# GpSimd squares the degree, two chunks' norm steps are joined, and VectorE's last stretch is reordered

## The chip, the cores and the metric

The kernel runs on one core of a Trainium2 chip. Times are device microseconds (us) of one execution; lower is better. Each engine (TensorE, VectorE, ScalarE, GpSimd, SyncE) works through its own stream of instructions in order and waits on semaphores for the others.

## What is computed

Two graph layers over N = 2048 nodes with 64 features, each added to its input and normalised over the features. In the first, neighbours are weighted by 0.5 to the power of their rank, counted from the end of a row of the adjacency matrix; the second is the part that the change touches:

```python
deg = jnp.clip(jnp.sum(adj, axis=1, keepdims=True) + 1.0, 1.0, None)
h_neigh = (adj @ X + X) / deg
z = jnp.concatenate([X, h_neigh], axis=1) @ W + b
out = jax.nn.relu(z)
norm = jnp.linalg.norm(out, axis=1, keepdims=True)
return out / jnp.maximum(norm, L2_EPS)          # L2_EPS = 1e-12
...
x = _layernorm(x + _L1_gnn_ref(x, adj, L1_gnn_W, L1_gnn_b), axis=-1)
```

The kernel does not divide by the degree. It keeps `deg * z`, whose direction is the same, and so the lower bound of the squared norm is `1e-24 * deg * deg`.

## The kernel before

The nodes lie in 16 tiles of 128 rows (partitions). The matrix is loaded, transposed and ranked until about 72 us, with TensorE adding up the first layer; then TensorE adds up the second layer, `adj @ ysp` (line 1049), tile by tile until 97 us. What follows the sums of a tile is done in five chunks of tiles, `BATCHES = ((0, 4), (4, 8), (8, 12), (12, 14), (14, 16))`, numbered 0 to 4: `agg_done` says that the sums of a chunk are complete, and chunks 0 to 4 complete in that order.

For a chunk k the steps are small functions, and the lines at the end of VectorE's block call them in an order written by hand; nothing else sets the order. On VectorE: `clip(k)` (L694, degree from PSUM, at least 1), `total(k)` (L698, sum of three parts from PSUM), `limit(k)` (L703, the bound `1e-24 * degree * degree`), `add_u(k)` (L709), `norm_stats(k)` (L527, mean and squared spread by tile, two tiles per instruction), `mean_square(k)`, `add_spread(k)`, `clamp(k)` (L719, L724, L730: the squared norm, and its maximum with the bound), `centre(k)` (L744), `scale(k)` (L753), `shift_mean(k)` (L739), `add_x1(k)` (L758), `spread_stats(k)` (L527 again) and `output(k)` (L771). `need(k, name)` waits until that step of VectorE itself has finished.

Between these steps stand other engines. ScalarE multiplies `u1` by the degree (`weigh_u`, L463, released by `clip`, wanted by `add_u`), does the `relu` (L468, released by `add_u`, wanted by `norm_stats`), scales chunks 1, 3 and 4 (`shift_scale`, L473, released by `shift_mean`), and writes the outputs of chunks 0 and 1 (L479). GpSimd raises the squared norm of chunks 0 to 3 to the power -0.5 (`norm_power`, L359, released by `clamp`, wanted by `scale` or `shift_mean`) and, behind `spread_stats`, forms the variance (L364) and its power -0.5 (L367, `spread_power`). Chunk 4 takes its roots from ScalarE and refines them on VectorE (L784 to L856), so that its chain of small steps closes the kernel. SyncE stores chunks in the order 0, 1, 2, 4, 3 (L308).

GpSimd's queue at the end, in order, is `norm_power(0)`, `norm_power(1)`, `spread_power(0)`, `norm_power(2)`, `spread_power(1)`, `norm_power(3)`, `spread_power(2)`, `spread_power(3)`.

Of the kernel before, what the change touches and what calls it, by code (L numbers as in the profile page):

```python
# [5 lines left out]
P = 128  # L6
N, D = 2048, 64
# [59 lines left out]
def build(nc, x, adj, w0, b0, w1, b1, out):  # L67
    with ExitStack() as ctx:
        def sb(name, shape, dt):
            return ctx.enter_context(nc.sbuf_tensor(name, shape, dt))  # L70
# [4 lines left out]
        def sem(name):  # L75
            return ctx.enter_context(nc.semaphore(name))
# [30 lines left out]
        degree = sb("degree", [P, NB], F32)  # L107
        bound = sb("bound", [P, NB], F32)
        square = sb("square", [P, NB], F32)
        power = sb("power", [P, RT], F32)  # L110
        own = sb("own", [P, NB], F32)
        eps = sb("eps", [P, 1], F32)
        root = sb("root", [P, 2, NB], F32)
# [57 lines left out]
        weighted = [sem(f"weighted{k}") for k in range(len(BATCHES))]  # L171
        z_ready = [sem(f"z_ready{k}") for k in range(len(BATCHES))]
        relued = [sem(f"relued{k}") for k in range(len(BATCHES))]
        clamped = [sem(f"clamped{k}") for k in range(len(BATCHES))]
        norm_ready = [sem(f"norm_ready{k}") for k in range(len(BATCHES))]
        shift_ready = [sem(f"shift_ready{k}") for k in range(len(BATCHES))]
# [41 lines left out]
        def batch(k):  # L218
            return slice(*BATCHES[k])

        def size(k):
            return BATCHES[k][1] - BATCHES[k][0]

        def rows(q):
            return slice(q * RT, q * RT + RT)
# [85 lines left out]
        @block.gpsimd  # L311
        def _(pool):
            nc.gpsimd.memset(ident32[:], 0.0).then_inc(zeroed, 1)
            nc.gpsimd.memset(ident16[:], 0.0).then_inc(zeroed, 1)
            nc.gpsimd.memset(suffix[:], -float(EXP1)).then_inc(zeroed, 1)
            nc.gpsimd.memset(rest[:], -float(EXP1)).then_inc(zeroed, 1)

            def select(t, op, fill, s=1):
                return nc.gpsimd.affine_select(out=t[:, :], in_=t[:, :], compare_op=op, fill=fill, base=0,
                                               pattern=[[-s, P]], channel_multiplier=s)  # L320
            pool.wait_ge(zeroed, 4)
            select(ident32, ALU.not_equal, 1.0).then_inc(ident32_ready, 1)
# [12 lines left out]

            def bare(r, h):
                pool.wait_ge(ranked, RT * (r - 2) + RT - h)
                n = slice(h * CH, (h + 1) * CH)
                nc.gpsimd.tensor_scalar(nat[:, r - 2, n], whole(units.index((TILE, r)))[:, n], UNIT, -(UNIT + N), ALU.mult,  # L339
                                        ALU.add).then_inc(nat_ready, 1)  # L340

            def add_diagonal(q):
                for b in range(RT * q, RT * q + RT):
                    if q == 3 and b % RT >= 2:
                        pool.wait_ge(adj3_ready, b % RT - 1)
                    else:
                        pool.wait_ge(cnt_done[q % 2], min(step(q, RT * q) + 2, (q // 2 + 1) * NB))
                    d = adj_block(q, b, b % RT)
                    nc.gpsimd.tensor_tensor(d, d, ident16[:, :], ALU.add).then_inc(diag_ready, 1)  # L349

            for r in (2, 3):
                for h in range(RT - 1, -1, -1):
                    bare(r, h)
            for q in range(Q):
                add_diagonal(q)

            def norm_power(k):
                pool.wait_ge(clamped[k], 1)
                nc.gpsimd.tensor_tensor(small[:, 3, batch(k)], square[:, batch(k)], power[:, 0:size(k)],  # L359
                                        ALU.pow).then_inc(norm_ready[k], 1)  # L360

            def spread_power(k):
                pool.wait_ge(spread_ready[k], size(k) // 2)
                nc.gpsimd.tensor_scalar(small[:, 0, batch(k)], stats[:, 0, batch(k), 2], 1.0 / D, LN_EPS, ALU.mult,  # L364
                                        ALU.add).then_inc(variance_ready[k], 1)
                pool.wait_ge(variance_ready[k], 1)
                nc.gpsimd.tensor_tensor(small[:, 1, batch(k)], small[:, 0, batch(k)], power[:, 0:size(k)],  # L367
                                        ALU.pow).then_inc(root_ready[k], 1)

            norm_power(0)  # L370
            norm_power(1)
            spread_power(0)
            norm_power(2)
            spread_power(1)
            norm_power(3)
            spread_power(2)
            spread_power(3)
# [131 lines left out]
        def _(dve):  # L509
# [167 lines left out]
            def need(k, name):  # L677
                dve.wait_ge(chain, made[k, name])
# [19 lines left out]
                done(nc.vector.reduce_sum(t0[:, batch(k), :], sums(k)[:, :, 0:PD].rearrange("p t (k d) -> p t d k", k=PARTS),  # L698
                                          AX_X), k, "total")

            def limit(k):
                dve.wait_ge(degree_ready[k], 1)
                done(nc.vector.scalar_tensor_tensor(out=bound[:, batch(k)], in0=degree[:, batch(k)], scalar=SS_MIN,  # L703
                                                    in1=degree[:, batch(k)], op0=ALU.mult, op1=ALU.mult), k, "limit")

            def add_u(k):
                need(k, "total")
                dve.wait_ge(weighted[k], size(k))
# [6 lines left out]
                    done(stat, k, "norm_stats")  # L715

            def mean_square(k):
                need(k, "norm_stats")
                done(nc.vector.scalar_tensor_tensor(out=square[:, batch(k)], in0=stats[:, 1, batch(k), 1], scalar=float(D),  # L719
                                                    in1=stats[:, 1, batch(k), 1], op0=ALU.mult, op1=ALU.mult), k, "mean_square")  # L720

            def add_spread(k):
                need(k, "mean_square")
                done(nc.vector.tensor_tensor(square[:, batch(k)], square[:, batch(k)], stats[:, 1, batch(k), 2], ALU.add),  # L724
                     k, "add_spread")

            def clamp(k):
                need(k, "add_spread")
                need(k, "limit")
                nc.vector.tensor_tensor(square[:, batch(k)], square[:, batch(k)], bound[:, batch(k)],  # L730
                                        ALU.max).then_inc(clamped[k], 1)

            def shift_mean(k):
                need(k, "norm_stats")
                if k in LAST:
                    need(k, "norm_inverse")
                else:
                    dve.wait_ge(norm_ready[k], 1)
# [8 lines left out]
            def scale(k):  # L747
                need(k, "centre")
                if k in LAST:
                    need(k, "norm_inverse")  # L750
                else:
                    dve.wait_ge(norm_ready[k], 1)
# [108 lines left out]

            clip(0)
            total(0)
            limit(0)
            clip(1)
            total(1)
            add_u(0)
            add_u(1)
            limit(1)
            norm_stats(0)  # L870
            norm_stats(1)
            mean_square(0)
            mean_square(1)
            add_spread(0)
            add_spread(1)
            clamp(0)
            clamp(1)
            centre(0)
            clip(2)
            total(2)  # L880
# [1 line left out]
            add_u(2)  # L882
            add_x1(0)
            shift_mean(1)
            limit(2)
            spread_stats(0)
            total(3)
            clip(3)
            norm_stats(2)
            limit(3)  # L890
            mean_square(2)
            add_x1(1)
            add_spread(2)
            add_u(3)
            clamp(2)
            spread_stats(1)
            centre(2)
            clip(4)
            total(4)
            limit(4)  # L900
            norm_stats(3)
            add_u(4)
            mean_square(3)
            scale(2)
            add_spread(3)
            norm_stats(4)
            clamp(3)
            mean_square(4)
            add_x1(2)
            add_spread(4)  # L910
            product(4)
            clamp(4)
# [276 lines left out]
```

## Time and profile before

| | us |
|---|---|
| median of 2 runs | 108.48 (108.17 to 108.78) |
| the profiled execution, whole | 108.12 |
| its span, first to last instruction | 106.1 |

| engine | busy us | share of the span | instructions |
|---|---|---|---|
| TensorE (PE) | 90.1 | 85% | 894 |
| VectorE (DVE) | 71.3 | 67% | 190 |
| ScalarE (ACT) | 57.2 | 54% | 133 |
| GpSimd (POOL) | 25.3 | 24% | 52 |

The profile is that of one execution. The shares are means over stages with different limits, so the end of the kernel is read from rows with times: the chain of work that ended last, and the timeline, in which each row has an instruction's start, its duration, its engine and line, what it writes and reads, and in brackets how long the engine was idle ahead of it and what released it. On VectorE the next instruction can start a little before the end that a row gives, so starts are what count. L numbers are lines of the kernel before.

### The profile page before, as it was taken

To read this page: it belongs to the slowest core of one execution; us is meant where nothing else is said; L and a number is where in the kernel's file an instruction comes from. 1 tells how busy PE (TensorE), PEld (TensorE's weight loads), DVE (VectorE), ACT (ScalarE), POOL (GpSimd) and SP (SyncE) were. 2 spreads that over 40 slices of the span, in tenths; PEclk is the share of its full clock that TensorE was granted. 3 is DMA by queue.
4 is the path that set the end of the run, shared out by engine and by line. 5 is a ranking of instruction groups with operands and counts; after the bars stand their busy time and mean duration, and the time that the engine had idled before them with its cause. 6 is when DMAs were issued, how large, how long until landed. Compare 5 with 4: busy or idle time off the path is not lost.

```text
span 106.1 us, 2446 instructions
## 1 busy us (share of the span) xinstructions
PE 90.1 (85%) x894; PEld 73.1 (69%) x894; DVE 71.3 (67%) x190; ACT 57.2 (54%) x133; POOL 25.3 (24%) x52
## 2 busy tenths in 40 slices
PE   5938799999999989996999969999999999995000
PEld 2316458778767757775788848889989999994000
DVE  2223563444559989999389994148994439999991
ACT  0503767455863546753678867981132218479650
POOL 6300000000002242399207310001000000466870
PEclk9999999999999999999999999999999999999755
DMA  2999999999999999998897392000000000000224
GB/s 47 284 316 364 355 337 321 384 422 387 388 417 387 364 327 384 375 188 168 285 350 158 69 176 51 6 0 0 0 6 0 0 0 6 0 0 4 51 57 91
DMA packets 22139, 19.98 MB, mean 188 GB/s; under 512 B 12656, under 2 KB 16752, under 8 KB 21872
## 3 DMA queue, kind: packets, MB, share of 16 engines
q1 hardware_dynamic: 21968, 19.79, 61.2%
q8 instruction: 7, 0.11, 0.4%
q14 instruction: 4, 0.03, 0.1%
q10 hardware_dynamic: 160, 0.03, 0.1%
HBM read 17.47 MB, written 0.52 MB: 169 GB/s over the span
## 4 chain that ended last, share of the span: by engine, by line
PE 41%; DMA 26%; DVE 23%; issue 4%; SPq 2%; POOL 1%; DVEq 0%
DMA stage<-in_adj_dram 22%; PE acc L1009 8%; PE acc L1049 7%; PE cnt L1049 5%; PE cnt L996 5%; PE cnt L998 5%; PE tmp L976 4%; DMA adjT<-nat 4%; PE tmp L1037 3%; DVE stats L527 3%; DVE t L698 3%; DVE adjT L657 3%; DVE stage L594 2%; DVE nat L583 2%; DVE xs L643 1%
## 5 line engine op out<-in xcount | busy, mean ns | idle before, releaser
L404 ACT ACTIVATE wts<-cnt 128x512 int16<-128x512 f32 (+1 forms) x64 | 34.3, 544 | 24.4 <-PE cnt L998 24.2
L1009 PE MATMUL acc<-sup,wts 128*128 128x192 bf16 x224 | 28.2, 246 | 1.1 <-DVE t L546 0.9
L657 DVE COPY adjT<-tmp 128x1024 bf16<-128x1024 bf16 x22 | 15.1, 685 | 13.8 <-PE tmp L976 13.8
L1009 PEld LDWEIGHTS acc<-sup,wts 128*128 128x128 bf16 x224 | 19.4, 98 | 6.3 <-ACT wts L404 1.0
L998 PE MATMUL cnt<-adjT,suffix 128*128 128x512 bf16 (+1 forms) x64 | 22.5, 352 | 0.9 <-DVE adjT L657 0.9
L996 PE MATMUL cnt<-adjT,rest 128*128 128x512 bf16 (+1 forms) x60 | 21.2, 353 | 1.5 <-DMA adjT<-nat 0.9
L976 PEld LDWEIGHTS tmp<-ident,stage 128*128 128x128 bf16 x176 | 11.4, 98 | 7.2 <-DMA stage<-in_adj_dram 1.8
L339 POOL TENSOR_SCALAR nat<-stage 128x512 bf16<-128x512 f32 x8 | 6.9, 871 | 37.4 <-DVE stage L594 37.4
L976 PE MATMUL tmp<-ident,stage 128*128 128x128 bf16 x176 | 13.4, 219 | 2.1 <-DMA stage<-in_adj_dram 2.0
L1049 PE MATMUL acc<-ysp,adjT 128*128 128x194 bf16 x128 | 11.8, 247 | 0.0
L349 POOL TENSOR_TENSOR adjT<-adjT,ident 128x128 bf16<-128x128 bf16 x16 | 6.9, 460 | 17.8 <-DVE adjT L601 12.6
L1049 PEld LDWEIGHTS acc<-ysp,adjT 128*128 128x128 bf16 x128 | 10.8, 98 | 0.3
L594 DVE TENSOR_TENSOR_SCAN stage<-stage,minus 128x512 int16<-128x512 f32 x8 | 10.1, 1264 | 0.0
L359 POOL TENSOR_TENSOR small<-square,power 128x4 f32<-128x4 f32 (+1 forms) x4 | 4.2, 1057 | 19.8 <-DVE square L730 19.8
L996 PEld LDWEIGHTS cnt<-adjT,rest 128*128 128x128 bf16 x60 | 5.9, 98 | 3.2 <-ACT wts L404 1.7
L998 PEld LDWEIGHTS cnt<-adjT,suffix 128*128 128x128 bf16 x64 | 6.3, 98 | 1.1 <-issue 1.0
L463 ACT ACTIVATE u<-u,degree 128x64 f32<-128x64 f32 x16 | 4.3, 336 | 4.8 <-DVE degree L694 4.7
L1049 PE MATMUL cnt<-ysp,adjT 128*128 128x194 bf16 x64 | 6.0, 247 | 0.0
L527 DVE BATCH_NORM_STATS2 stats<-t 128x6 f32<-128x128 f32 x23 | 5.7, 286 | 0.1
L1049 PE MATMUL tmp<-ysp,adjT 128*128 128x194 bf16 x64 | 5.5, 247 | 0.0
L565 DVE TENSOR_TENSOR left<-tmp,ysp 128x256 f32<-128x256 f32 x4 | 1.7, 423 | 5.5 <-ACT ysp L415 5.5
L1049 PEld LDWEIGHTS cnt<-ysp,adjT 128*128 128x128 bf16 x64 | 5.4, 98 | 0.0
(112 smaller groups left out, 112.2 us busy)
## 6 DMA issues: line engine op xcount, KB each, us to landing
stage<-in_adj_dram SPq DMA_DIRECT2D x10, 1024.0 KB, 9.9
stage<-in_adj_dram SPq DMA_DIRECT2D x12, 512.0 KB, 8.8
xs<-in_x_dram SPq DMA_DIRECT2D x2, 256.0 KB, 5.9
out_dram<-xs SPq DMA_DIRECT2D x3, 128.0 KB, 2.0
out_dram<-xs SPq DMA_DIRECT2D x2, 64.0 KB, 1.7
wd<-in_L_gnn_W_dram SPq DMA_DIRECT2D x4, 16.0 KB, 7.3
adjT<-nat SPq DMA_TRANSPOSE x3, 9.5
wd<-in_L_gnn_weight_dram ACTq DMA_DIRECT2D x2, 16.0 KB, 5.3
```

Source lines behind the costliest of these rows:

```text
L339: nc.gpsimd.tensor_scalar(nat[:, r - 2, n], whole(units.index((TILE, r)))[:, n], UNIT, -(UNIT + N), ALU.mult, ALU.add).then_inc(nat_ready, 1)
L349: nc.gpsimd.tensor_tensor(d, d, ident16[:, :], ALU.add).then_inc(diag_ready, 1)
L404: nc.scalar.activation(wts[:, c, n % WRING, 0:w].bitcast(I16), cnt[:, c, 0:w], ACT.Relu).then_inc(w_ready[c], 1)
L463: nc.scalar.activation(u1[:, t, :], u1[:, t, :], ACT.Copy, scale=degree[:, t:t + 1]).then_inc(weighted[k], 1)
L527: yield nc.vector.bn_stats(stats[:, k, t:t + 2, :].rearrange("p s c -> p (s c)"), data[:, t:t + 2, :].rearrange("p t d -> p d t"))
L594: nc.vector.tensor_tensor_scan(out=low[:, first:last][:, ::-1], data0=whole(u)[:, first:last][:, ::-1], data1=minus[:, 0:1].to_broadcast([ ...
L657: nc.vector.tensor_copy(adjT[:, q, bp // 2, :, bp % 2 * 2:bp % 2 * 2 + 2, :], bank.bitcast(BF16).rearrange("p (r k n) -> p r k n", r=RT, k ...
L976: last = nc.tensor.transpose(bank[:, (2 * r + k) * P:(2 * r + k + 1) * P], halves[:, r, 2 * j0 + 1:2 * (j0 + P):2], ident16[:, :])
L996: nc.tensor.matmul(total, rest[:, :], block_of(q, b + 1), start=False, stop=False, skip_group_check=True)
L998: nc.tensor.matmul(total, suffix[:, :], block_of(q, b), start=(b == NB - 1), stop=True, skip_group_check=True).then_inc(cnt_done[c], 1)
L1009: last = nc.tensor.matmul(acc[:, c * RT + r, 0:PD], wts[:, c, n % WRING, r * P:(r + 1) * P], sup[:, b, :], start=(b == NB - 1 and r % 2 == ...
L1049: last = nc.tensor.matmul(agg[g][:, r, 0:PD + 2], adj_block(g, b, r), ysp[:, b, 0:PD + 2], start=first, stop=(b == NB - 1), skip_group_che ...
```

## The change

Four things change, all in the steps behind the second layer's sums.

1. `limit(k)` leaves VectorE. GpSimd makes `degree * degree` (`square_degree`), and `clamp` becomes one instruction that multiplies this by 1e-24 and takes the maximum with the squared norm; it waits for GpSimd's product besides its own engine's step.
2. `mean_square`, `add_spread`, `clamp` and `norm_power` of chunks 0 and 1 are joined: one instruction over eight tiles each, in place of two over four.
3. VectorE's hand-written order around chunks 2 to 4 is another: `norm_stats(2)` ahead of `clip(3)`, `centre(2)` and `clamp(2)` ahead of `add_x1(1)`, `scale(2)` ahead of `norm_stats(3)`, and `add_x1(2)` ahead of `add_spread(3)`.
4. GpSimd's queue holds the four new products.

```diff
-        power = sb("power", [P, RT], F32)
+        power = sb("power", [P, 2 * RT], F32)
...
+        def joined(k):
+            return slice(BATCHES[0][0], BATCHES[1][1]) if k == 0 else batch(k)
+
+        def with_it(k):
+            return (0, 1) if k == 0 else (k,)
+
+        def leader(k):
+            return 0 if k == 1 else k
...
+            def square_degree(k):
+                for j in with_it(k):
+                    pool.wait_ge(degree_ready[j], 1)
+                nc.gpsimd.tensor_tensor(bound[:, joined(k)], degree[:, joined(k)], degree[:, joined(k)],
+                                        ALU.mult).then_inc(degree_squared[k], 1)
+
             def norm_power(k):
                 pool.wait_ge(clamped[k], 1)
-                nc.gpsimd.tensor_tensor(small[:, 3, batch(k)], square[:, batch(k)], power[:, 0:size(k)],
+                v = joined(k)
+                nc.gpsimd.tensor_tensor(small[:, 3, v], square[:, v], power[:, 0:v.stop - v.start],
                                         ALU.pow).then_inc(norm_ready[k], 1)
...
             def clamp(k):
                 need(k, "add_spread")
-                need(k, "limit")
-                nc.vector.tensor_tensor(square[:, batch(k)], square[:, batch(k)], bound[:, batch(k)],
-                                        ALU.max).then_inc(clamped[k], 1)
+                dve.wait_ge(degree_squared[k], 1)
+                v = joined(k)
+                nc.vector.scalar_tensor_tensor(out=square[:, v], in0=bound[:, v], scalar=SS_MIN, in1=square[:, v],
+                                               op0=ALU.mult, op1=ALU.max).then_inc(clamped[k], 1)
```

`mean_square` and `add_spread` take `joined(k)` for `batch(k)` in the same way, the first with a `need` for both chunks' statistics; `scale` and `shift_mean` wait for `norm_ready[leader(k)]`.

VectorE from the first statistics of the norm (`BN_STATS`, `norm_stats(0)`) to `scale(0)`, the `TENSOR_TENSOR` that waits for `norm_ready0`. Before:

```order
L527 BN_STATS stats<-t 128x6 [waits relued0]
L527 BN_STATS stats<-t 128x6
L527 BN_STATS stats<-t 128x6 [waits relued1]
L527 BN_STATS stats<-t 128x6
L719 SCALAR_TENSOR_TENSOR square<-stats 128x4 [waits chain] x2
L724 TENSOR_TENSOR square<-square,stats 128x4 [waits chain] x2
L730 TENSOR_TENSOR square<-square,bound 128x4 [waits chain] x2
L744 SCALAR_TENSOR_TENSOR t<-stats,t 128x256 [waits chain]
L694 TENSOR_SCALAR degree<-acc 128x4 [waits agg_done]
L698 TENSOR_REDUCE t<-acc 128x256 [waits agg_done]
L753 TENSOR_TENSOR t<-t,small 128x256 [waits norm_ready0,chain]
```

The same place in the changed kernel:

```order
L547 BN_STATS stats<-t 128x6 [waits relued0]
L547 BN_STATS stats<-t 128x6
L547 BN_STATS stats<-t 128x6 [waits relued1]
L547 BN_STATS stats<-t 128x6
L736 SCALAR_TENSOR_TENSOR square<-stats 128x8 [waits chain]
L742 TENSOR_TENSOR square<-square,stats 128x8 [waits chain]
L748 SCALAR_TENSOR_TENSOR square<-bound,square 128x8 [waits degree_squared0,chain]
L762 SCALAR_TENSOR_TENSOR t<-stats,t 128x256 [waits chain]
L714 TENSOR_SCALAR degree<-acc 128x4 [waits agg_done]
L718 TENSOR_REDUCE t<-acc 128x256 [waits agg_done]
L771 TENSOR_TENSOR t<-t,small 128x256 [waits norm_ready0,chain]
```

Three pairs are three single instructions; what stands between the clamp and `scale(0)` is the same.

GpSimd's queue from its first power on (`small<-square,power` is `norm_power`, the two rows behind it with `small<-stats` and `small<-small,power` are `spread_power`). Before:

```order
L359 TENSOR_TENSOR small<-square,power 128x4 [waits clamped0]
L359 TENSOR_TENSOR small<-square,power 128x4 [waits clamped1]
L364 TENSOR_SCALAR small<-stats 128x4 [waits spread_ready0]
L367 TENSOR_TENSOR small<-small,power 128x4 [waits variance_ready0]
L359 TENSOR_TENSOR small<-square,power 128x4 [waits clamped2]
L364 TENSOR_SCALAR small<-stats 128x4 [waits spread_ready1]
L367 TENSOR_TENSOR small<-small,power 128x4 [waits variance_ready1]
L359 TENSOR_TENSOR small<-square,power 128x2 [waits clamped3]
```

The same queue in the changed kernel:

```order
L370 TENSOR_TENSOR bound<-degree 128x8 [waits degree_ready1,degree_ready0]
L376 TENSOR_TENSOR small<-square,power 128x8 [waits clamped0]
L370 TENSOR_TENSOR bound<-degree 128x4 [waits degree_ready2]
L381 TENSOR_SCALAR small<-stats 128x4 [waits spread_ready0]
L384 TENSOR_TENSOR small<-small,power 128x4 [waits variance_ready0]
L370 TENSOR_TENSOR bound<-degree 128x2 [waits degree_ready3]
L376 TENSOR_TENSOR small<-square,power 128x4 [waits clamped2]
L370 TENSOR_TENSOR bound<-degree 128x2 [waits degree_ready4]
L381 TENSOR_SCALAR small<-stats 128x4 [waits spread_ready1]
L384 TENSOR_TENSOR small<-small,power 128x4 [waits variance_ready1]
L376 TENSOR_TENSOR small<-square,power 128x2 [waits clamped3]
```

Two powers of 128x4 are one of 128x8, and four products stand among the powers, each waiting for a `clip` of VectorE.

VectorE in the third stretch, from `clip(3)` (`degree<-tmp`, waiting for `agg_done`) to the statistics behind `add_x1(1)`. Before, with `norm_stats(2)` behind it:

```order
L694 TENSOR_SCALAR degree<-tmp 128x2 [waits agg_done]
L527 BN_STATS stats<-t 128x6 [waits relued2]
L527 BN_STATS stats<-t 128x6
L703 SCALAR_TENSOR_TENSOR bound<-degree 128x2 [waits degree_ready3]
L719 SCALAR_TENSOR_TENSOR square<-stats 128x4 [waits chain]
L758 TENSOR_TENSOR t<-t,x 128x256 [waits scaled1]
L724 TENSOR_TENSOR square<-square,stats 128x4 [waits chain]
L709 TENSOR_TENSOR t<-t,u 128x128 [waits weighted3,chain]
L730 TENSOR_TENSOR square<-square,bound 128x4 [waits chain]
L527 BN_STATS stats<-t 128x6 [waits chain]
L527 BN_STATS stats<-t 128x6
L744 SCALAR_TENSOR_TENSOR t<-stats,t 128x256 [waits chain]
```

In the changed kernel:

```order
L714 TENSOR_SCALAR degree<-tmp 128x2 [waits agg_done]
L736 SCALAR_TENSOR_TENSOR square<-stats 128x4 [waits chain]
L718 TENSOR_REDUCE t<-tmp 128x128 [waits agg_done]
L742 TENSOR_TENSOR square<-square,stats 128x4 [waits chain]
L762 SCALAR_TENSOR_TENSOR t<-stats,t 128x256 [waits chain]
L748 SCALAR_TENSOR_TENSOR square<-bound,square 128x4 [waits degree_squared2,chain]
L776 TENSOR_TENSOR t<-t,x 128x256 [waits scaled1]
L724 TENSOR_TENSOR t<-t,u 128x128 [waits weighted3,chain]
L547 BN_STATS stats<-t 128x6 [waits chain]
L547 BN_STATS stats<-t 128x6
```

`centre(2)` (L744, now L762) stands ahead of the clamp, and `add_x1(1)` (L758, now L776) and `add_u(3)` (L709, now L724) behind it.

## Rows read from the trace of the kernel before

**Rows 1.** The page's head and TensorE's row of 40 slices, busy tenths.
```profile
span 106.1 us, 2446 instructions
...
PE   5938799999999989996999969999999999995000
```

**Rows 2.** Chain of waits, 90 to 94.5 us: start us, us, what.
```profile
90.22 0.90 DVE stats L527 x4
...
91.56 0.16 DVE square L730
...
92.13 0.88 DVE t L698
93.00 0.03 DVEq L752
...
93.08 0.20 DVE t L753
```

**Rows 3.** Timeline, TensorE's last matmuls and VectorE's `clip(4)`: start, duration, what.
```profile
91.50 5.50 PE L1049 MATMUL tmp<-ysp,adjT 128*128 128x194 bf16 x64
...
97.31 0.15 DVE L694 TENSOR_SCALAR degree<-tmp 128x2 f32<-128x2 f32 x1
```

**Rows 4.** Windows (us, VectorE busy (count), clock, DMA share, GB/s) and VectorE's timeline.
```profile
93.08:100.36 7.28, 7.24 (x38) 0.94 0.09 20
...
94.17 0.15 DVE L703 SCALAR_TENSOR_TENSOR bound<-degree 128x4 f32<-128x4 f32 x1
94.24 0.48 DVE L527 BATCH_NORM_STATS2 stats<-t 128x6 f32<-128x128 f32 x2
...
96.09 0.16 DVE L724 TENSOR_TENSOR square<-square,stats 128x4 f32<-128x4 f32 x1
96.30 0.29 DVE L709 TENSOR_TENSOR t<-t,u 128x128 f32<-128x128 f32 x1
```

**Rows 5.** Timeline, 88.3 to 90.6 us, VectorE and ScalarE.
```profile
88.36 0.16 DVE L694 TENSOR_SCALAR degree<-cnt 128x4 f32<-128x4 f32 x1 [0.24 <-PE cnt L1049]
...
89.76 0.42 ACT L468 ACTIVATE t<-t 128x256 f32<-128x256 f32 x1
...
90.07 0.15 DVE L703 SCALAR_TENSOR_TENSOR bound<-degree 128x4 f32<-128x4 f32 x1
90.21 0.30 DVE L527 BATCH_NORM_STATS2 stats<-t 128x6 f32<-128x128 f32 x1
```

**Rows 6.** Timeline, VectorE, the second `add_spread` and the first clamp.
```profile
91.36 0.16 DVE L724 TENSOR_TENSOR square<-square,stats 128x4 f32<-128x4 f32 x1
91.44 0.16 DVE L730 TENSOR_TENSOR square<-square,bound 128x4 f32<-128x4 f32 x1
```

**Rows 7.** Groups, GpSimd from 87 us: shapes, count | busy us, mean ns | idle.
```profile
L367 POOL TENSOR_TENSOR small<-small,power 128x4 f32<-128x4 f32 x3 | 3.0, 1015 | 0.2
L359 POOL TENSOR_TENSOR small<-square,power 128x2 f32<-128x2 f32 x1 | 0.9, 946 | 0.2 <-DVE square L730 0.2
L367 POOL TENSOR_TENSOR small<-small,power 128x2 f32<-128x2 f32 x1 | 0.7, 697 | 0.1
L364 POOL TENSOR_SCALAR small<-stats 128x4 f32<-128x4 f32 x3 | 0.6, 206 | 1.2 <-DVE stats L527 1.2
L364 POOL TENSOR_SCALAR small<-stats 128x2 f32<-128x2 f32 x1 | 0.4, 359 | 0.3 <-DVE stats L527 0.3
```

**Rows 8.** Timeline, GpSimd: first power, those behind `clamp(2)` and `clamp(3)`.
```profile
91.68 1.26 POOL L359 TENSOR_TENSOR small<-square,power 128x4 f32<-128x4 f32 x1 [18.99 <-DVE square L730]
...
96.74 1.01 POOL L359 TENSOR_TENSOR small<-square,power 128x4 f32<-128x4 f32 x1 [0.64 <-DVE square L730]
...
99.30 0.95 POOL L359 TENSOR_TENSOR small<-square,power 128x2 f32<-128x2 f32 x1 [0.15 <-DVE square L730]
```

**Rows 9.** Timeline, GpSimd, the last three of eight equal conversions.
```profile
43.04 0.62 POOL L339 TENSOR_SCALAR nat<-stage 128x512 bf16<-128x512 f32 x1 [1.41 <-DVE stage L594]
44.82 3.20 POOL L339 TENSOR_SCALAR nat<-stage 128x512 bf16<-128x512 f32 x2 [1.16 <-DVE stage L594]
```

More of the change, by code:

```diff
@@ L173, in build @@
         relued = [sem(f"relued{k}") for k in range(len(BATCHES))]
+        degree_squared = [sem(f"degree_squared{k}") for k in range(len(BATCHES))]
         clamped = [sem(f"clamped{k}") for k in range(len(BATCHES))]
@@ L368, in spread_power @@
                                         ALU.pow).then_inc(root_ready[k], 1)
+            square_degree(0)
             norm_power(0)
-            norm_power(1)
+            square_degree(2)
             spread_power(0)
+            square_degree(3)
             norm_power(2)
+            square_degree(4)
             spread_power(1)
@@ L699, in total @@
                                           AX_X), k, "total")
[L701 to L704, printed above, removed]
             def add_u(k):
@@ L717, in mean_square @@
             def mean_square(k):
-                need(k, "norm_stats")
-                done(nc.vector.scalar_tensor_tensor(out=square[:, batch(k)], in0=stats[:, 1, batch(k), 1], scalar=float(D),
-                                                    in1=stats[:, 1, batch(k), 1], op0=ALU.mult, op1=ALU.mult), k, "mean_square")
+                for j in with_it(k):
+                    need(j, "norm_stats")
+                v = joined(k)
+                done(nc.vector.scalar_tensor_tensor(out=square[:, v], in0=stats[:, 1, v, 1], scalar=float(D),
+                                                    in1=stats[:, 1, v, 1], op0=ALU.mult, op1=ALU.mult), k, "mean_square")
             def add_spread(k):
                 need(k, "mean_square")
-                done(nc.vector.tensor_tensor(square[:, batch(k)], square[:, batch(k)], stats[:, 1, batch(k), 2], ALU.add),
-                     k, "add_spread")
+                v = joined(k)
+                done(nc.vector.tensor_tensor(square[:, v], square[:, v], stats[:, 1, v, 2], ALU.add), k, "add_spread")
             def clamp(k):
                 need(k, "add_spread")
-                need(k, "limit")
-                nc.vector.tensor_tensor(square[:, batch(k)], square[:, batch(k)], bound[:, batch(k)],
-                                        ALU.max).then_inc(clamped[k], 1)
+                dve.wait_ge(degree_squared[k], 1)
+                v = joined(k)
+                nc.vector.scalar_tensor_tensor(out=square[:, v], in0=bound[:, v], scalar=SS_MIN, in1=square[:, v],
+                                               op0=ALU.mult, op1=ALU.max).then_inc(clamped[k], 1)
             def shift_mean(k):
@@ L737, in shift_mean @@
                 else:
-                    dve.wait_ge(norm_ready[k], 1)
+                    dve.wait_ge(norm_ready[leader(k)], 1)
                 nc.vector.scalar_tensor_tensor(out=small[:, 2, batch(k)], in0=stats[:, 1, batch(k), 1], scalar=-1.0,
@@ L751, in scale @@
                 else:
-                    dve.wait_ge(norm_ready[k], 1)
+                    dve.wait_ge(norm_ready[leader(k)], 1)
                 nc.vector.tensor_tensor(t2[:, batch(k), :], t2[:, batch(k), :], spread(small[:, 3, batch(k)]),
@@ L863, in _ @@
             total(0)
-            limit(0)
             clip(1)
@@ L868, in _ @@
             add_u(1)
-            limit(1)
             norm_stats(0)
@@ L872, in _ @@
             mean_square(0)
-            mean_square(1)
             add_spread(0)
-            add_spread(1)
             clamp(0)
-            clamp(1)
             centre(0)
@@ L884, in _ @@
             shift_mean(1)
-            limit(2)
             spread_stats(0)
+            norm_stats(2)
+            clip(3)
+            mean_square(2)
             total(3)
[L888 to L891, printed above, removed]
+            add_spread(2)
+            centre(2)
+            clamp(2)
             add_x1(1)
-            add_spread(2)
             add_u(3)
-            clamp(2)
             spread_stats(1)
-            centre(2)
             clip(4)
             total(4)
-            limit(4)
+            scale(2)
             norm_stats(3)
@@ L903, in _ @@
             mean_square(3)
-            scale(2)
+            add_x1(2)
             add_spread(3)
@@ L908, in _ @@
             mean_square(4)
-            add_x1(2)
             add_spread(4)
```

## Prediction

> **What bounds the kernel now.** First the page's head and its slices: TensorE is full until slice 36 of 40, and then idle [rows 1]; the diff touches nothing ahead of 87 us but the width of a constant, so only the end counts. Then the chain of waits there: from 90.2 us it runs through VectorE, instruction by instruction, with one short wait in VectorE's queue (DVEq) at 93.00, just ahead of L753 at 93.08 [rows 2]. L753 is `scale(0)`, the first user of GpSimd's first power. Then the timeline: TensorE's last matmul ends at 97.0 (91.50 + 5.50), and `clip(4)`, which waits for it, starts at 97.31 [rows 3], so TensorE has 0.3 us to spare. From 93.08 to 100.36 VectorE is busy for 7.24 of 7.28 us [rows 4]. Behind that come the last chunk's small steps, two `output`s and two stores, in the same order before and after. Nothing behind VectorE can win time back: what its stream gains or loses up to `shift_mean(3)`, at 100.36, is the change in the time.
>
> **The change, part by part.** I cut the stream in three: up to the first clamp; from there to `scale(0)`; and from `scale(0)` to `shift_mean(3)`.
>
> *Up to the clamp: nothing gained.* `limit(0)` and `limit(1)` go, and three pairs of 128x4 steps (`mean_square`, `add_spread`, `clamp`) become three of 128x8. `limit(0)` stood in a gap in which VectorE waited for TensorE (0.24 us ahead of `clip(1)` at 88.36). `limit(1)`, 90.07, was done at 90.22, but the statistics wait for ScalarE's relu (89.76 + 0.42 = 90.18) and started at 90.21, as soon as they could [rows 5]. So ScalarE and TensorE hide both, and without them nothing starts earlier; uncovered they would be worth 0.07 us each. The four statistics end at 91.12 (90.22 + 0.90), and the joined `mean_square` needs them all: it starts then, 0.03 or 0.04 later, where the second of the pair starts now. Each joined step then waits for the one ahead, as the second of each pair does: the second clamp stands on the chain at 91.56 [rows 2]. The joined clamp starts at **91.56**; the first clamp of today starts at 91.44, as early as the `add_spread` of its own chunk allows, the second one's at 91.36 filling its wait [rows 6]. So the first norm is 0.12 us later and the second no earlier, and `centre(0)` stays where it is. Eight columns against four cost nothing visible. The product that `clamp` now waits for is made by GpSimd from degrees that stand at 88.6, by an operation nearest to its 128x4 multiply-add of 0.21 us [rows 7]: it has over two microseconds of cover.
>
> A rule speaks the other way. The Trainium skill, page "VectorE: DVE Perf Modes", section "The TRN2 errata — SBUF-src ops pay a fixed extra latency per instruction", says that a fixed cost lies between instructions, so one larger instruction pays it once. By that rule three starts of about 0.07 us, 0.2 us in all, would come back; by the rows, none, since the second of each pair runs while the first one's result is awaited.
>
> *Clamp to `scale(0)`: a longer wait.* Today the first power starts 0.24 us behind the start of the first clamp (91.44, 91.68) and ends at 92.94 [rows 6, 8]; `scale(0)` starts 0.14 later. Meanwhile VectorE does `centre(0)`, `clip(2)` and `total(2)`, whose end is at 93.01 (92.13 + 0.88) [rows 2]; a next instruction starts some 0.08 ahead of such an end (94.17 + 0.15 against 94.24 [rows 4]), so it could have gone on at 92.93 and waits 0.15 for GpSimd already. In the new order the power starts at 91.80 and `scale(0)` at 91.80 + d + 0.14, with d the time of a 128x8 power: **d - 1.14 us** later than 93.08. The trace has no 128x8 power. It has 128x4 at 1.01, the very first at 1.26, and 128x2 at 0.70 and 0.95 [rows 7, 8]. Two columns more cost 0.31 (0.70 to 1.01), 0.155 each, so eight cost 1.01 + 0.62 = 1.63. The first one's extra 0.25 I add: it is not what VectorE does beside it, as the power at 96.74 runs beside a `centre` and a `total` too and takes 1.01 [rows 8]. So d = 1.88. From below the bound is 1.01 (columns free, no extra), with `scale(0)` then held by VectorE itself at 92.96; from above 1.26 + 1.01 = 2.27, both of today's. I take 1.88 because the rows give a slope and the operation stays the same; `scale(0)` is then **0.74 us late**, at 93.82. The second norm, ready with the first, buys nothing: `shift_mean(1)` stands behind `add_x1(0)` and does not wait today.
>
> *`scale(0)` to `shift_mean(3)`.* Today 7.28 us [rows 4]. I walked the new order with today's steps from start to start: 0.07 for a small one, 0.34 for 128x256, 0.21 for 128x128 and for a statistic, 0.46 for `total(3)` and `total(4)`, and 0.03 or 0.04 behind the end of what it needs. From `scale(0)` that gives: `shift_mean(1)` 1.01, `clip(3)` 1.90, `clamp(2)` 2.95, `clip(4)` 3.97, `scale(2)` 4.50, `clamp(3)` 5.93, `clamp(4)` 6.51, `shift_mean(3)` 6.99. The 0.29 gained is: three `limit`s at 0.07, 0.21; `add_u(3)`, which starts 0.21 behind `add_spread(2)` (96.09, 96.30) as it waits for ScalarE [rows 4], and in the new order finds its data, 0.13; the same wait of `add_u(4)`, 0.07; less 0.12, since `add_spread(4)` comes right behind the `mean_square(4)` that it needs, with `add_x1(2)` no longer between. But `shift_mean(3)` also needs the power behind `clamp(3)`: 5.93 + 0.22 to its start + 0.95 + 0.11 to the user = 7.21, later than 6.99. With the 0.95 that this very instruction takes now (99.30 [rows 8]) the gain is only **0.07 us**; with the 0.70 of the other 128x2 power it would be 0.29. I take 0.07.
>
> The other engines on the way: GpSimd's products of 128x2 stand ahead of `norm_power(2)` and `spread_power(1)` and wait for `clip(3)` and `clip(4)`, 1.90 and 3.97, before those powers could start (3.19 and 4.3): no wait. They take 0.21 to 0.36 [rows 7]. `spread_power(0)` holds GpSimd until 2.95, so `norm_power(2)` starts at 3.3 to 3.45, and `scale(2)` can start at 4.45 to 4.6 against the 4.50 of the walk: at most 0.1, which I put at nothing. TensorE: `clip(4)` at 93.82 + 3.97 = 97.79, behind 97.0.
>
> Sum: +0.74 - 0.07 = **+0.67 us**. The profiled execution took 108.12 us (span 106.1 [rows 1], 2.0 around it), which gives 108.8. It lies 0.36 below the median shown, 108.48, the middle of only two runs at 108.17 and 108.78; I forecast 108.8 and let the range carry that difference.
>
> **The rivals.**
> *A flat power.* If eight columns cost little more than four, d is 1.01 to 1.30. `scale(0)` moves by -0.12 (VectorE's own bound) to +0.16, the rest gives 0.07 to 0.29, and TensorE's 97.0 takes back up to 0.1: 107.8 to 108.2. For it: part of a power is fixed, since 128x2 is more than half of 128x4. Against it: the 0.31 between 0.70 and 1.01. The Trainium skill, page "GPSIMD Engine Reference", section "3.1 Elementwise — side-by-side cycle accounting", gives about 2.6 cycles an element at 1.2 GHz for a two-input operation; by that, an estimate, four more columns cost 0.01 us, d would be 1.27 and the time 108.2. The trace does not agree for a power.
> *Dearer than two.* d of 2.3 to 3.3, or products that hold GpSimd's queue by 0.3 each where VectorE awaits a power: 109.1 to 110.2. Nothing in the rows asks for it but the scatter of first uses, 0.25.
> *Slower by over 2%.* GpSimd loses speed beside VectorE: of eight equal conversions, six take 0.62 us and the last two 1.6 each, 2.6 times as much [rows 9]. Then d = 4.9, `scale(0)` is 3.7 us late, the time 111.8. It decides from d = 3.4 on (2.17 + 1.14 + 0.07). Against it: no power of the eight takes over 1.26.
>
> **How the numbers follow.** The power by its slope: 0.62; its own range is +0.20 (d 1.63, gain 0.29) to +1.06 (d 2.27, gain 0.07), 108.3 to 109.2. Flat 0.20, dearer 0.15, contention 0.03. To leave out no more than 2 in 10 the range takes in the first, most of the flat case and the near end of the dearer one, with the 0.36 of the median above: 107.9 to 109.6. 2% is 2.17 us, about what a measurement can tell from no change: faster by that needs several times all that these steps hold, 0.01; slower 0.03; the same 0.96.
>
> **What would show it.** Right: the clamp of 128x8 starts at 91.56, or 3.20 behind `clip(1)` if all ahead of it has shifted; the power starts 0.24 behind it and lasts 1.6 to 2.3; VectorE idles 0.5 to 1.0 us ahead of `scale(0)`; from there to `shift_mean(3)` it takes 7.0 to 7.2. Wrong: a power under 1.3; a clamp under 3.1 behind `clip(1)`, by which the limits or the pairs were on the path; a wait ahead of `scale(2)` over 0.3, GpSimd's queue.

## The result, and the profile after

| | before | after |
|---|---|---|
| median, us | 107.98 (42 runs, 107.23 to 109.3) | 108.79 (43 runs, 107.78 to 109.68) |
| ratio to before | | 1.0061, 95% interval 1.0042 to 1.0081 |
| span of the profiled execution, us | 106.1 | 106.9 |

The change costs 0.66 us (0.0061 of 107.98; by the interval 0.45 to 0.87). The ratio leaves out the slow executions that come now and then with either kernel, and the medians in the table do not, which is why those lie 0.81 apart. The forecast was +0.67. The sum came out; of the four stretches below that make it up, none came out closer than 0.08.

What happens ahead of the end differs from execution to execution: `clip(1)` starts anywhere from 87.65 to 89.25 us in the profiled executions below. So I read the end from `clip(1)` on, where executions of one kernel and kernels with the same instructions agree to 0.02 us. There are four stretches, in us from start to start, with differences taken before rounding:

| | before | after | forecast of the difference | measured |
|---|---|---|---|---|
| `clip(1)` to the (first) clamp | 3.08 | 3.27 | +0.12 | +0.20 |
| clamp to `scale(0)` | 1.64 | 2.15 | +0.62 | +0.52 |
| `scale(0)` to `shift_mean(3)` | 7.28 | 7.03 | -0.07 | -0.25 |
| `shift_mean(3)` to the last `output` | 3.14 | 3.45 | 0 | +0.31 |
| sum | 15.13 | 15.91 | +0.67 | +0.78 |

VectorE of the changed kernel, timeline (start, duration, what), the stretch of [rows 5, 6]:

```profile
91.02 0.17 DVE L736 SCALAR_TENSOR_TENSOR square<-stats 128x8 f32<-128x8 f32 x1
91.22 0.17 DVE L742 TENSOR_TENSOR square<-square,stats 128x8 f32<-128x8 f32 x1
91.42 0.17 DVE L748 SCALAR_TENSOR_TENSOR square<-bound,square 128x8 f32<-128x8 f32 x1
91.51 0.42 DVE L762 SCALAR_TENSOR_TENSOR t<-stats,t 128x256 f32<-128x256 f32 x1
91.84 0.15 DVE L714 TENSOR_SCALAR degree<-acc 128x4 f32<-128x4 f32 x1
91.92 0.95 DVE L718 TENSOR_REDUCE t<-acc 128x256 f32<-128x768 f32 x1
93.58 0.42 DVE L771 TENSOR_TENSOR t<-t,small 128x256 f32<-128x256 f32 x1 [0.71 <-POOL small L376]
```

The last row is `scale(0)`: VectorE stands idle for 0.71 us and the releaser is GpSimd's power, the wait that was forecast. The chain of waits shows the same at that place, where [rows 2] had only VectorE:

```profile
91.42 0.18 DVE square L748
91.60 0.07 issue
91.67 1.78 POOL small L376
93.46 0.03 issue
93.48 0.05 DVEq L770
93.53 0.04 issue
93.58 0.06 DVE t L771
```

GpSimd's timeline, for [rows 7, 8]:

```profile
91.67 1.77 POOL L376 TENSOR_TENSOR small<-square,power 128x8 f32<-128x8 f32 x1 [3.01 <-DVE square L748]
...
96.84 1.12 POOL L376 TENSOR_TENSOR small<-square,power 128x4 f32<-128x4 f32 x1
97.93 0.19 POOL L370 TENSOR_TENSOR bound<-degree 128x2 f32<-128x2 f32 x1
98.20 0.40 POOL L381 TENSOR_SCALAR small<-stats 128x4 f32<-128x4 f32 x1
98.69 1.12 POOL L384 TENSOR_TENSOR small<-small,power 128x4 f32<-128x4 f32 x1
99.79 0.69 POOL L376 TENSOR_TENSOR small<-square,power 128x2 f32<-128x2 f32 x1
```

The power behind `clamp(3)`, 0.95 before, is 0.69 here, while two powers of 128x4 take 1.12 and a multiply-add of the same width 0.40, where 1.01 and 0.21 were usual. So the durations on GpSimd changed together with the order on VectorE.

The windows of VectorE (as in [rows 4]), and its timeline where the last stretch begins:

```profile
93.58:100.61 7.03, 7.00 (x35) 0.87 0.09 20
88.15:93.58 5.43, 4.48 (x15) 1.00 0.01 3
100.61:104.06 3.45, 2.97 (x24) 0.50 0.22 47
```

```profile
100.61 0.14 DVE L757 SCALAR_TENSOR_TENSOR small<-stats,small 128x2 f32<-128x2 f32 x1
100.99 0.17 DVE L802 RECIPROCAL small<-square 128x2 f32<-128x2 f32 x1 [0.24 <-issue]
101.07 0.14 DVE L823 SCALAR_TENSOR_TENSOR small<-root 128x2 f32<-128x2 f32 x1
```

`norm_recip(4)` (L802) starts 0.38 behind `shift_mean(3)` (L757); before it was 0.07. The row names no releaser ("issue"), and what the reciprocal waits for, `clamp(4)`, was done at 100.29. That loss was in no term of the forecast.

### The profile page after: what moved, and what is told of

Read it like the earlier page. It is cut to its first block, busy times and chain, and to the rows that moved or that the text cites. A ratio compares the mean times of both kernels' runs of the same rounds, so it can differ in the third digit from the quotient of the medians.

```text
span 106.9 us, 2442 instructions
## 1 busy us (share of the span) xinstructions
PE 91.0 (85%) x894; PEld 73.8 (69%) x894; DVE 70.9 (66%) x182; ACT 56.9 (53%) x133; POOL 24.6 (23%) x55
## 4 chain that ended last, share of the span: by engine, by line
PE 49%; DMA 24%; DVE 17%; issue 4%; POOL 2%; SPq 1%; DVEq 0%; ACT 0%
DMA stage<-in_adj_dram 20%; PE acc L1019 11%; PE acc L1059 7%; PE cnt L1006 7%; PE cnt L1008 6%; PE tmp L986 5%; PE cnt L1059 5%; DMA adjT<-nat 4%; PE tmp L1047 3%; DVE stats L547 3%; DVE adjT L677 2%; DVE nat L603 2%; POOL small L376 2%; PE acc L1028 1%; DVE t L718 1%
## 5 line engine op out<-in xcount | busy, mean ns | idle before, releaser
L349 POOL TENSOR_SCALAR nat<-stage 128x512 bf16<-128x512 f32 x8 | 5.8, 730 | 38.2 <-DVE stage L614 38.2
L614 DVE TENSOR_TENSOR_SCAN stage<-stage,minus 128x512 int16<-128x512 f32 x8 | 10.6, 1319 | 0.0
L1085 PE MATMUL cnt<-wts 128*128 128x512 bf16 x10 | 4.7, 632 | 1.2 <-DVE wts L624 1.2
```

The source lines that it names most:

```text
L614: nc.vector.tensor_tensor_scan(out=low[:, first:last][:, ::-1], data0=whole(u)[:, first:last][:, ::-1], data1=minus[:, 0:1].to_broadcast([ ...
L1085: nc.tensor.matmul(cnt[:, 0, :], wts[:, 0, 0, 0:P], wts[:, 0, 0, :], start=True, stop=True, skip_group_check=True)
```

## The experiments

Each run was timed beside the kernel before on the same chip; `probe_power`, `centre_late` and `after_centre_late` were executed once each, for their traces. The stretches are those of the table above. "End" is from `clip(1)` to the last `output`, 15.13 before and 15.91 after.

**What a power costs.** Eight powers of constants in GpSimd's idle time of the kernel before:

```diff
+            for i, n in enumerate((4, 4, 8, 8, 2, 2, 16, 1)):
+                nc.gpsimd.tensor_tensor(probe[:, 2 + i, 0:n], probe[:, 0, 0:n], probe[:, 1, 0:n], ALU.pow).then_inc(probe_set, 1)
             norm_power(0)
```

> The kernel before, with eight extra powers of constants put into GpSimd's queue behind the last diagonal (about 72.7 us, where GpSimd was idle until 91.7): widths 4, 4, 8, 8, 2, 2, 16, 1. Theory A (a power costs a fixed part and 0.155 us a column; the first power of the kernel pays 0.25 us more): the first probe takes 1.26, the second 1.01, the 128x8 ones 1.63, 128x2 0.70, 128x16 2.9, 128x1 0.54, and the real first power at 91.7 then takes 1.01, no longer 1.26. Theory B (the extra is lost to VectorE: a GpSimd instruction that starts while a VectorE instruction with two SBUF inputs runs waits until that one is nearly over): the same slope, but the real first power still takes 1.26, and probes show 0.1 to 0.35 us extra where such a VectorE instruction runs at their start, whether first or not. Theory C (columns nearly free): 128x8 under 1.3.

(The cut leaves out where the constants are set.) Groups of GpSimd (busy us, mean ns), and the first real power in the timeline:

```profile
L376 POOL TENSOR_TENSOR probe<-probe 128x8 f32<-128x8 f32 x2 | 3.2, 1633 | 0.0
L376 POOL TENSOR_TENSOR probe<-probe 128x16 f32<-128x16 f32 x1 | 2.9, 2897 | 0.0
L376 POOL TENSOR_TENSOR probe<-probe 128x4 f32<-128x4 f32 x2 | 2.0, 1037 | 0.0
L376 POOL TENSOR_TENSOR probe<-probe 128x2 f32<-128x2 f32 x2 | 1.4, 692 | 0.0
L376 POOL TENSOR_TENSOR probe<-probe 128x1 f32<-128x1 f32 x1 | 0.6, 552 | 0.0
```

```profile
71.93 1.03 POOL L376 TENSOR_TENSOR probe<-probe 128x4 f32<-128x4 f32 x1
...
90.97 1.24 POOL L363 TENSOR_TENSOR small<-square,power 128x4 f32<-128x4 f32 x1 [9.06 <-DVE square L738]
```

The slope is straight: 0.155 us a column from 4 to 16 columns, (2.90 - 1.04) / 12, and 128x8 takes the 1.63 that the forecast had worked out. But the very first power of the kernel takes 1.03 and the ninth, at the old place, still 1.24. The extra 0.25 is not one of first use: theory A falls on that point, and theory B stands.

**What holds GpSimd.** `centre(0)`, which reads two tensors from SBUF, goes behind `total(2)`, in the kernel before and in the changed one:

```diff
-            centre(0)
             clip(2)
             total(2)
+            centre(0)
             scale(0)
```

> The kernel before with centre(0) moved behind total(2), so that VectorE runs no instruction with two SBUF inputs when GpSimd's first power starts. If such an instruction holds GpSimd (the extra 0.25 us of the first power): the first power takes 1.01 instead of 1.26. If it is the first use of the code: still 1.26. scale(0) then waits for centre(0) itself: 4.75 us behind clip(1) against 4.71, no gain in time.

> The changed kernel with centre(0) moved behind total(2). If the hold by VectorE is real: the 128x8 power takes 1.64 to 1.66 instead of 1.78, and scale(0) starts 5.31 us behind clip(1) against 5.43. If not: 1.78 and 5.43.

Timeline of the kernel before with this edit:

```profile
91.65 1.03 POOL L359 TENSOR_TENSOR small<-square,power 128x4 f32<-128x4 f32 x1 [18.99 <-DVE square L730]
92.65 1.24 POOL L359 TENSOR_TENSOR small<-square,power 128x4 f32<-128x4 f32 x1
```

```profile
92.61 0.41 DVE L744 SCALAR_TENSOR_TENSOR t<-stats,t 128x256 f32<-128x256 f32 x1
```

The extra moves with `centre(0)` from the first power to the second, which now starts 0.04 behind it. In the changed kernel the 128x8 power takes 1.66 with the edit instead of 1.77, and `scale(0)` starts 5.31 behind `clip(1)` instead of 5.43 (end 15.79). In the kernel before, `scale(0)` now waits for `centre(0)` and starts 4.78 behind `clip(1)` (4.75 was expected, 4.71 it was), and the end is 15.19: that wait costs a little more than the power gives.

How much is lost can be read in four places: it is the time from GpSimd's start to VectorE's next one, less 0.03 to 0.07. `centre(0)` had 0.29 to go until VectorE's next start at the first power before (lost 0.25), 0.17 in the changed kernel (0.11 to 0.14); `add_x1(1)` 0.18 at the power of 96.84 (0.11); `add_x1(2)` 0.31 at the power behind `clamp(3)` before (0.25). The multiply-add of 0.40 belongs here too: `scale(2)`, started at 98.14, had 0.27 to go at 98.20.

Two kinds of rows of the kernel before bound this. The power at 96.74 starts beside the statistics of 96.58, which read one tensor, and takes its plain 1.01; and `scale(0)`, with two inputs, starts at 93.08 in the middle of the second power and takes 0.42 like every other one of its kind. So a VectorE instruction with one input did not hold GpSimd, and a power under way did not hold VectorE. The two slow conversions of [rows 9] fit as well. Each started beside a long VectorE instruction with two SBUF inputs:

```profile
44.77 1.29 DVE L594 TENSOR_TENSOR_SCAN stage<-stage,minus 128x512 int16<-128x512 f32 x1
45.97 1.57 DVE L643 TENSOR_TENSOR xs<-xs,b0row 128x1024 f32<-128x1024 f32 x1
```

The first, from 44.82, had 1.15 to go until VectorE's next start and took 1.65 in place of 0.62, 1.03 more; the second, from 46.44, had 1.14 to go (to 47.57) and took 1.58, 0.96 more. That is the same delay, less 0.12 and 0.18, and needs no slower rate of work. The conversion at 43.04 starts beside a VectorE copy out of PSUM (from 42.87) and takes its 0.62.

**The join alone, undone, and the width alone.** `join_only` is the kernel before with the four steps of chunks 0 and 1 joined; `unjoined` is the changed kernel with `joined(k)` giving `batch(k)` and the pairs back in both queues; `split_power` keeps the joined steps on VectorE and halves the power (`scale` and `shift_mean` then wait for the power of their own chunk):

```diff
             def norm_power(k):
-                pool.wait_ge(clamped[k], 1)
-                v = joined(k)
+                pool.wait_ge(clamped[leader(k)], 1)
+                v = batch(k)
...
             norm_power(0)
+            norm_power(1)
```

> The kernel before with the joining alone (mean_square, add_spread, clamp and norm_power of chunks 0 and 1 over eight tiles); limits and order as before. If the wide power is what makes the changed kernel slower: from clip(1) to scale(0) 5.4 us against 4.71 before, and the whole 0.6 to 0.8 us slower than before (ratio 1.006 to 1.008). If the join is harmless and the loss comes from the new order or GpSimd's queue: 4.7 to 4.9 us and a ratio near 1.000.

> The changed kernel with the joining undone: two small steps and two powers again for chunks 0 and 1, products on GpSimd and the new order kept. If the join is the loss: clip(1) to scale(0) back at 4.7 us, and the removed limits and the new order show their own worth: 0 to 0.3 us faster than before (ratio 0.997 to 1.000), unless VectorE's last stretch still waits 0.3 us for ScalarE's root (then ratio 1.000 to 1.002). If the loss is in the order or the products: still 0.5 us slower.

> The changed kernel with the joined small steps on VectorE kept, but the power as two of 128x4, both released by the one clamp. The width of the power alone: scale(0) starts 0.4 to 0.7 us earlier than in the changed kernel; against before the clamp is 0.1 to 0.2 us late, so clip(1) to scale(0) is 4.75 to 4.9 us. If the width costs nothing, it stays at 5.4 us.

| | ratio (interval) | `clip(1)` to clamp | to `scale(0)` | to `shift_mean(3)` | to `norm_recip(4)` | end |
|---|---|---|---|---|---|---|
| before | | 3.08 | 4.71 | 7.28 | 0.07 | 15.13 |
| after | 1.0061 (1.0042 to 1.0081) | 3.27 | 5.43 | 7.03 | 0.38 | 15.91 |
| `join_only` | 1.0111 (1.0041 to 1.0181) | 3.28 | 5.43 | 7.27 | 0.07 | 15.83 |
| `unjoined` | 0.998 (0.9942 to 1.0017) | 3.08 | 4.71 | 7.03 | 0.06 | 15.05 |
| `split_power` | 1.0025 (0.9985 to 1.0064) | 3.28 | 4.81 | 7.03 | 0.37 | 15.28 |

(`scale(0)` is counted from `clip(1)`, the next two columns each from the step ahead.) The join is the loss: alone it makes 0.70 us, undone it takes the 0.71 at `scale(0)` back. Of this the width is 0.62 (5.43 to 4.81). The other 0.09 is the clamp, 0.20 later, less what `centre(0)` then takes from the first power (1.14 us in `split_power`, 1.26 before). The clamp is 0.07 later than forecast: the joined `mean_square` starts 0.10 behind the last statistic's end (90.64 + 0.28 to 91.02), not 0.03. It waits for both chunks' statistics, the second time with a wait of its own in VectorE's stream, and I put the 0.07 down to that; no run has the joined step without it.

**VectorE's stretch.** The new order alone, and the products alone (`limit` gone, old order and pairs):

> The kernel before with VectorE's new order alone (limits kept on VectorE, no joining). scale(0) 4.71 us behind clip(1), as before. From scale(0) to shift_mean(3): three limits at 0.07 are back, so 7.03 + 0.2 = 7.2 to 7.25 us; the order alone is worth 0.05 or nothing. GpSimd's powers behind add_x1(1) and add_u(4) take 1.12 as in the changed kernel if VectorE's two-input instructions hold them, 1.01 if the products did it.

> The kernel before with the limits taken from VectorE and the products put on GpSimd, order and pairs as before. scale(0) 4.71 us behind clip(1): limits 0 and 1 were hidden. From scale(0) to shift_mean(3) 7.28 - 0.2 = 7.1 us if nothing else holds VectorE, 7.2 if the power behind clamp(3) still takes 0.95 beside add_x1(2). From clip(1) to the last output 14.9 to 15.1 us, ratio 0.997 to 1.000.

`order_only`: `scale(0)` 4.71, then 7.17, end 15.01, ratio 0.9977 (0.9947 to 1.0007). `squares_only`: 4.71, then 7.28, end 15.12, ratio 0.9955 (0.9921 to 0.9988). Both expectations were off, the first by a little (7.2 to 7.25) and the second more (7.1 or 7.2). The products alone give this stretch nothing: `shift_mean(3)` waits for the power behind `clamp(3)`, and that starts beside `add_x1(2)`:

```profile
99.26 0.42 DVE L778 TENSOR_TENSOR t<-t,x 128x256 f32<-128x256 f32 x1
99.30 0.93 POOL L376 TENSOR_TENSOR small<-square,power 128x2 f32<-128x2 f32 x1
```

The order alone moves `add_x1(2)` ahead and gives 0.11; only both together give 0.25. In `order_only`, with no product in the queue, the power behind `clamp(2)` takes 1.12 all the same: `add_x1(1)` lengthens it, not the products. By ratio `squares_only` is better than was expected and than its trace, which shows no gain at the end. What the 0.4% is stays open: the part ahead of `clip(1)` varies by more than that from execution to execution.

**The late reciprocal.** Two suspects at first: ScalarE's `norm_root(4)`, late because the output of chunk 1 ahead of it waits for GpSimd's slowed `spread_power(1)`, and GpSimd's multiply-add, which ends just as the reciprocal starts. `root_early` takes the first away:

```diff
-            output(1)
+            output(1, (4, 5))
             norm_root(4)
             shift_scale(3)
+            output(1, (6, 7))
             shift_scale(4)
```

> The changed kernel with ScalarE's queue altered: of the four output tiles of chunk 1, two come ahead of norm_root(4) and two behind shift_scale(3). In the changed kernel norm_recip(4) starts 0.38 us behind shift_mean(3) (0.07 before), and ScalarE's norm_root(4) ends 0.40 behind it. Theory S (VectorE waits for ScalarE's root, late since output(1) waits for GpSimd): the root ends ahead of shift_mean(3), norm_recip(4) starts 0.07 behind it, norm_half(4) 0.15, and from clip(1) to the last output it takes 15.6 us against 15.91. Theory G (norm_recip(4) is held by GpSimd's 0.2 us multiply-add that starts 0.17 behind shift_mean(3)): it stays 0.37 behind shift_mean(3), and 15.9 us.

```profile
100.26 0.19 ACT L504 ACTIVATE root<-square 128x2 f32<-128x2 f32 x1
100.53 0.14 DVE L758 SCALAR_TENSOR_TENSOR small<-stats,small 128x2 f32<-128x2 f32 x1
...
100.91 0.17 DVE L803 RECIPROCAL small<-square 128x2 f32<-128x2 f32 x1 [0.24 <-issue]
```

The root is done at 100.45, ahead of `shift_mean(3)`, and the reciprocal is 0.38 late as before (end 15.91, ratio 1.0066, 1.0033 to 1.0099). That looked like the second theory. But `unjoined` has the same neighbours on every engine and starts its reciprocal after 0.06 (there `norm_half(4)` behind it waits 0.2 for the root). What differed was how many instructions VectorE had had: 228 records in the trace, waits included, in the four kernels with the delay, and 231, 233 or 236 in the others. So a third theory, tested with three one-column memsets in VectorE's idle time ahead of `clip(0)`:

```diff
             for k in LAST:
                 own_spread(k)
+            for i in range(3):
+                nc.vector.memset(pad[:, i:i + 1], 0.0)
```

> The changed kernel with three memsets of one column each added to VectorE's stream in its idle time ahead of clip(0), so that its instructions stand at the same places in the stream as in the unjoined kernel (231 records against 228). In all four kernels of the changed stream length norm_recip(4) starts 0.37 to 0.39 us behind shift_mean(3), and in all six others 0.06 or 0.07, with the same neighbours. Theory I (the place in VectorE's instruction stream decides: the delay is one of fetching or sequencing): 0.06 to 0.07 here, norm_half(4) then waits for ScalarE's root as in the unjoined kernel (0.42 behind shift_mean(3)), and 15.8 us from clip(1) to the last output. Theory G (GpSimd's multiply-add holds the reciprocal): 0.38 again, 15.9 us.

```profile
100.73 0.14 DVE L758 SCALAR_TENSOR_TENSOR small<-stats,small 128x2 f32<-128x2 f32 x1
100.79 0.16 DVE L803 RECIPROCAL small<-square 128x2 f32<-128x2 f32 x1
100.90 0.19 POOL L382 TENSOR_SCALAR small<-stats 128x4 f32<-128x4 f32 x1 [0.31 <-DVE stats L548]
100.93 0.19 ACT L505 ACTIVATE root<-square 128x2 f32<-128x2 f32 x1
...
101.15 0.16 DVE L824 SCALAR_TENSOR_TENSOR small<-root 128x2 f32<-128x2 f32 x1 [0.21 <-ACT root L505]
```

Three instructions more, and the delay is gone: 0.06. From `clip(1)` to that point VectorE's starts are otherwise those of the changed kernel, and GpSimd's multiply-add stands where it stood. The second theory falls: how many instructions stand ahead in VectorE's stream decides. Behind it the other wait appears, 0.21 for ScalarE's root, so that the end is 15.78, and only 0.13 us is won (ratio 1.0049, 1.0018 to 1.008, too wide to tell this from the changed kernel). Both sat in the same place in the changed kernel and hid each other: taking either one away alone gives 0 or 0.13 of the 0.31.

**A version without the losses.** The join undone, and ScalarE's root early, first as in `root_early`, then with chunk 1's last two tiles apart, one behind `shift_scale(3)` and one behind `spread_root(4)`:

> The changed kernel without the joining and with ScalarE's queue of root_early. Both losses that the traces show are taken away (the wide power, 0.7 us; the late root, 0.2 to 0.3 us), and the gain of VectorE's stretch (0.25) is kept: from clip(1) to the last output 14.86 us against 15.13 before, 0.25 us faster than before, ratio 0.997 to 0.998. If the root is not what holds VectorE: 15.05 us as without the ScalarE edit.

> The unjoined kernel with ScalarE's four output tiles of chunk 1 spread out: two ahead of norm_root(4), one behind shift_scale(3), one behind spread_root(4). Both of ScalarE's roots are then on time: from clip(1) to the last output 14.85 to 14.9 us against 15.13 before and 14.96 with two tiles ahead of shift_scale(4). 0.25 us faster than before, ratio 0.997 to 0.998. If ScalarE's roots are not what the tail waits for: 15.0 or more.

`unjoined_root`: end 14.96 against the 14.86 expected, ratio 0.998 (0.9951 to 1.0009). It had traded one wait for another: two tiles delay `shift_scale(4)` and with it the second root by 0.16. `unjoined_root2`: end 14.87, ratio 0.9981 (0.9943 to 1.0019). The end is 0.26 us shorter than before and 1.04 shorter than the changed kernel's, as expected to 0.02; by its median it is better than the changed kernel and cannot be told from the kernel before.

## Why the prediction came out, step by step

- **The clamp is no earlier.** Right: the removed limits 0 and 1 give nothing, since `unjoined`, with the limits gone, has the clamp at 3.08 as before, and neither does the joining. The joined clamp is 3.27 behind `clip(1)` against the 3.20 forecast; the 0.07 of the late `mean_square` was not in the sum. The joined steps follow each other at 0.20 us, like the second of each pair. The 0.2 us that the rule of the Trainium skill (page "VectorE: DVE Perf Modes", section "The TRN2 errata — SBUF-src ops pay a fixed extra latency per instruction") would have given back did not appear.
- **The power.** The slope was right (1.63 forecast, 1.63 measured alone). The extra of 0.25 was a wrong step: I excluded VectorE as its cause because the power at 96.74 ran beside a `centre` and took 1.01, but that `centre` started 0.24 behind the power. What counts is what runs when the power starts. Its real size here was 0.11 to 0.14, so d was 1.77 and not 1.88; with the later clamp the two errors leave `scale(0)` 0.71 late against 0.74.
- **`scale(0)` to `shift_mean(3)`.** The failed step is "I take 0.07", the choice of 0.95 for the power behind `clamp(3)`. It took 0.69, for in the new order `add_x1(2)` is over when that power starts (99.79; VectorE went on from it at 99.28). The stretch gained 0.25, close to the 0.29 that I had for VectorE alone; the rest is 0.04 ahead of `spread_stats(0)`, which with `limit(2)` gone stands so close behind `add_x1(0)` that it waits for its end. GpSimd's queue, put at nothing ahead of `scale(2)`, cost nothing there, though the power behind `clamp(2)` took 1.12.
- **Behind `shift_mean(3)`.** "In the same order before and after", so no change: wrong by 0.31. Two things lay in the same place, a start of VectorE that depends on the place in its stream, and ScalarE's root, late since `output(1)` ahead of it waits for `spread_power(1)`. The root needs both parts of the change to be late: from `shift_mean(3)` to the last `output` it is 3.12 in `order_only` and 3.13 in `squares_only`, as before (3.14), and 3.31 in `unjoined`, which has both.
- **The sum.** The gain missed in the third stretch (0.18) and the loss missed in the fourth (0.31) cancel in part, and 0.03 too much stood in the first two: 0.78 in the trace, 0.66 by the ratio, against 0.67. That the total agreed so closely is luck to that extent. So is some of how near the time itself came, 108.8 against a median of 108.79: the forecast started from one execution at 108.12, and the median of the kernel before is 107.98.
- **The rivals.** The flat power is refuted by 0.69, 1.04, 1.63 and 2.90 us for 2, 4, 8 and 16 columns; so is, for a power, the figure of the Trainium skill's page "GPSIMD Engine Reference", section "3.1 Elementwise — side-by-side cycle accounting". The power dearer than two of 128x4 is refuted too (1.77 against 2.27). Contention was real, but of another kind than the factor of 2.6 that I read from the conversions: here it added at most what was left of one VectorE instruction, for a power 0.25, and multiplied nothing.

## What to carry to other kernels

Joining two small steps that another engine turns into a slow one gains nothing where the pair already overlaps, and makes the first user wait for both: price the releasing step (here 0.16 us a column), not the instructions saved. Undoing the change part by part at fixed landmarks (`clip(1)`, `scale(0)`, `shift_mean(3)`) tells more than the total, where errors of opposite sign can give the right number. When a wait without a releaser appears, test a shift of the instruction in its stream before blaming its neighbours.

## What the hardware showed that I had not expected

- In these traces a GpSimd instruction that starts while VectorE runs one with two SBUF inputs of 128x256 loses the rest of that one's time less 0.03 to 0.07 us: 0.25 us at the first power, gone when `centre(0)` is moved, and then found in the second power. The other way round nothing is lost: in the kernel before `scale(0)` starts within a power and takes its 0.42. The Trainium skill, page "GPSIMD Engine Reference", section "1. Specifications", says that GpSimd's SBUF interfaces are shared with VectorE and names instructions with two SBUF inputs among the causes of contention; by that, these traces agree.
- A VectorE instruction whose data were ready (100.29) before the one ahead of it had started (100.61) began late in four kernels with 228 VectorE records, and not in ten with 231 to 236 (0.38 against 0.07 behind that start). Three more instructions ahead of it removed the delay. What it is in the stream (a fetch, or something else of the sequencer) no run here shows.
